# A new order of the turn on four engines, and the rounded half of the MLP's input written by ScalarE

**Profiler page.** The page is one execution under the profiler, slowest core; times in us unless marked ns, Lnnn a source line. Parts: engine busy times, 40 slices in busy tenths (PEclk is TensorE's granted clock), DMA queues, the critical chain, the costliest instruction groups (busy, mean ns, idle before and its releaser), DMA issues.

```text
span 311.6 us, 5688 instructions
## 1 busy us (share of the span) xinstructions
PE 279.9 (90%) x2036; PEld 262.5 (84%) x2036; DVE 217.1 (70%) x412; ACT 166.1 (53%) x296; POOL 115.6 (37%) x200
## 2 busy tenths in 40 slices
PE   2798998969699979997999989997999799979895
PEld 1697697869699979997999879997999799969794
DVE  1557876988869686768778776956696769557540
ACT  2263545816387437834684558452774384447271
POOL 5782357363430542146123712172314441321100
PEclk9999958979999999999999999997999999999999
DMA  6994203002100040004000410032000200000001
GB/s 185 427 405 169 89 15 115 1 2 91 34 2 0 2 126 34 0 0 125 34 0 0 108 51 0 0 83 76 0 0 0 67 2 0 2 34 1 2 34 36
DMA packets 9120, 18.33 MB, mean 59 GB/s; under 512 B 1169, under 2 KB 5521, under 8 KB 8722
## 3 DMA queue, kind: packets, MB, share of 16 engines
q1 hardware_dynamic: 8240, 17.19, 16.3%
q10 hardware_dynamic: 866, 0.95, 0.9%
HBM read 16.04 MB, written 2.10 MB: 58 GB/s over the span
## 4 chain that ended last, share of the span: by engine, by line
PE 70%; DVE 14%; POOL 6%; issue 4%; ACT 3%; DMA 1%; DVEq 0%; POOLq 0%; SPq 0%
PE ps L777 12%; PE ps L778 11%; PE ps L779 11%; PE ps L874 6%; DVE m_h L1253 5%; PE ps L902 5%; PE ps L838 5%; PE ps L894 5%; PE ps L851 3%; PE ps L886 3%; POOL sc L408 2%; PE ps L836 1%; DVE sf_l L1155 1%; PE ps L1020 1%; ACT sf_h L595 1%
## 5 line engine op out<-in xcount | busy, mean ns | idle before, releaser
L777 PE MATMUL ps<-m_h,w_h 128*128 128x256 f32 x128 | 38.9, 304 | 10.9 <-DVE m_l L1258 10.9
L443 POOL TENSOR_TENSOR soft<-soft,srec 128x640 f32<-128x640 f32 x16 | 20.4, 1276 | 74.9 <-DVE srec L1194 74.9
L777 PE MATMUL ps<-gl_h,w_h 128*128 128x256 f32 x128 | 37.5, 293 | 0.0
L778 PE MATMUL ps<-m_l,w_h 128*128 128x256 f32 x128 | 36.4, 284 | 0.0
L779 PE MATMUL ps<-m_h,w_l 128*128 128x256 f32 x128 | 36.3, 284 | 0.0
L779 PE MATMUL ps<-gl_h,w_l 128*128 128x256 f32 x128 | 36.2, 283 | 0.0
L778 PE MATMUL ps<-gl_l,w_h 128*128 128x256 f32 x128 | 36.2, 282 | 0.0
L777 PEld LDWEIGHTS ps<-m_h,w_h 128*128 128x128 f32 x128 | 24.7, 193 | 12.3 <-DVE m_h L1253 11.5
L641 ACT ACTIVATE late<-ps,small 128x256 f32<-128x256 f32 x64 | 26.7, 473 | 7.1 <-PE ps L779 7.1
L1263 DVE TENSOR_TENSOR gl_l<-late,gl_h 128x512 fp32r<-128x512 f32 x32 | 21.9, 687 | 10.3 <-ACT gl_h L644 10.3
L874 PE MATMUL ps<-vbd,pT 120*128 120x96 f32 (+1 forms) x192 | 25.5, 289 | 0.0
(11 more groups left out here) (239 smaller groups left out, 831.5 us busy)
## 6 DMA issues: line engine op xcount, KB each, us to landing
adj<-in_adj SPq DMA_DIRECT2D x8, 440.0 KB, 3.6
xT<-in_xT SPq DMA_DIRECT2D x8, 256.0 KB, 2.7
late<-in_wmod SPq DMA_DIRECT2D x1, 2048.0 KB, 14.8
x<-in_x SPq DMA_DIRECT2D x8, 256.0 KB, 3.3
stage<-in_w SPq DMA_DIRECT2D x2, 1024.0 KB, 6.0
out<-res SPq DMA_DIRECT2D x8, 256.0 KB, 2.1
const<-in_const SPq DMA_DIRECT2D x1, 688.0 KB, 9.9
stage<-in_wk SPq DMA_DIRECT2D x1, 512.0 KB, 7.8
```

The lines of the kernel that those rows point to most:

```text
L443: pool.tensor_tensor(soft[:, t], soft[:, t], srec[:, t].unsqueeze(2).broadcast_to([P, D * H, M]), ALU.mult).then_inc(probs_ready, 1)
L777: pe.matmul(out, wh, xh, start=first, stop=False, skip_group_check=True)
L778: pe.matmul(out, wh, xl, start=False, stop=False, skip_group_check=True)
```

**Timings so far.**

| | before |
|---|---|
| time, median of 3 runs | 316.0 us (313.41 to 317.36) |
| span of the profiled execution | 311.6 us (its own time was not listed apart from the three) |
| PE busy | 279.9 us (90%) |
| DVE busy | 217.1 us (70%) |
| ACT busy | 166.1 us (53%) |
| POOL busy | 115.6 us (37%) |
| stretch from 176.90 to 209.30, one turn | 32.40 us; PE 30.45, DVE 24.44, ACT 18.77, POOL 11.69 busy |
| the chain that ended last | PE 70%, DVE 14%, POOL 6% of the span; `m_h` copies (line 1253) 5% |
| m_h, the two copies of the turn at 176.88 | 2.81 us |

**Reference program.**

```python
# layer 0, for d in 0, 1 (the two directions of the adjacency)
self_feat = concat([v, q]) @ W_self.T + b_self
w = softmax(where(cond > 0, qh . kh / sqrt(dh), NEG) + label_bias)   # 16 heads, 20 keys
output = self_feat + sum_d (w @ kv) @ Wout[d] + bout[d]
y = v + relu(output)
# layer 1
y2 = y + gate_a * S5(ln(y) * (1 + scale_a) + shift_a)      # a complex scan along the sequence
m = (ln(y2) * (1 + scale_c) + shift_c) * (1 + scale_ff) + shift_ff
out = y2 + gate_ff * (gelu(m @ W1 + b1) @ W2 + b2)
```

**Patch.** The calls within `turn` are put into a new order on GpSimd, ScalarE, TensorE and VectorE. `mlp_input` on ScalarE reads PSUM twice and writes both `m_h` and `mt`; `mlp_high` on VectorE is gone, and `mlp_low` only subtracts. In `turn_bc` the first statistics of the last sample stand at its head; they stood at the end of the last full turn.

```diff
--- before.py
+++ after.py
@@ -477,17 +477,17 @@
                     .then_inc(gdu_ready, 1)
 
             def turn(un, ua, ub, uc):
+                rstd_of(ub, 0)
                 take_s5_params(ub)
-                take_mlp_params(ub)
-                take_gate(uc)
                 label_weights(ua)
                 key_blocks(ua)
-                rstd_of(ub, 0)
+                take_gate(uc)
                 skip_term(ub)
+                take_mlp_params(ub)
                 value_blocks(ua)
+                rstd_of(ub, 1)
                 probabilities(ua, 0)
                 probabilities(ua, 1)
-                rstd_of(ub, 1)
                 if un is not None:
                     x_parts(un)
 
@@ -624,7 +624,10 @@
                 act.wait_ge(lnt_ready[1], u + 1)
                 act.wait_ge(cur_f_s, u + 1)
                 waited(act, m_ls, KT * u)
+                waited(act, h_ready, FT // 2 * u)
                 for k in range(KT):
+                    act.activation(m_h[:, k], bank(B6, KT, N)[:, k], ACT.Identity, bias=cur_f[:, 2 + k:3 + k],
+                                   scale=cur_f[:, k:k + 1]).then_inc(m_hs, 1)
                     act.activation(mt[:, k], bank(B6, KT, N)[:, k], ACT.Identity, bias=cur_f[:, 2 + k:3 + k],
                                    scale=cur_f[:, k:k + 1]).then_inc(m_ready, 1)
 
@@ -661,25 +664,26 @@
                 act.activation(y2_kept[:], y2[:], ACT.Copy).then_inc(y2_copied, 1)
 
             def turn(un, ua, ub, uc):
+                gelus(uc, 0)
                 features_high(ua)
-                gelus(uc, 0)
+                s5_input(ub)
                 gelus(uc, 1)
+                gelus(uc, 2)
                 queries(ua, 0)
-                s5_input(ub)
+                keep_y2(uc)
                 queries(ua, 1)
-                gelus(uc, 2)
                 additive(ua)
-                keep_y2(uc)
                 gelus(uc, 3)
                 exponentials(ua, 0)
                 if un is not None:
                     label_float(un)
+                exponentials(ua, 1)
+                if un is not None:
                     tokens_high(un)
-                exponentials(ua, 1)
+                mlp_input(ub)
                 transposed(ua, 0)
                 mlp_output(uc)
                 transposed(ua, 1)
-                mlp_input(ub)
                 load_gelu_table(ub)
 
             def turn_bc(ub, uc):
@@ -961,33 +965,33 @@
                     .then_inc(vo_spread, 1)
 
             def turn(un, ua, ub, uc):
+                mlp_up(uc, 0)
                 rowsums(ua)
                 features(ua)
-                mlp_up(uc, 0)
+                mlp_up(uc, 1)
                 condition_part(ua)
-                mlp_up(uc, 1)
-                queries(ua, 0)
-                queries(ua, 1)
                 ln_transposes(ub, 0)
                 mlp_up(uc, 2)
+                queries(ua, 0)
+                s5_in(ub)
+                queries(ua, 1)
+                mlp_up(uc, 3)
                 additive(ua)
-                s5_in(ub)
-                mlp_up(uc, 3)
+                s5_out(ub)
                 scores(ua, 0)
-                s5_out(ub)
+                s5_transposes(ub)
                 scores(ua, 1)
-                s5_transposes(ub)
                 mlp_down(uc, 0, ua)
                 mlp_down(uc, 1, ua)
                 own_features(ua)
+                ln_transposes(ub, 1)
+                mlp_down(uc, 2, ua)
                 prob_transposes(ua, 0)
-                mlp_down(uc, 2, ua)
                 mlp_down(uc, 3, ua)
                 prob_transposes(ua, 1)
                 attend(ua, 0)
-                ln_transposes(ub, 1)
+                mlp_transposes(uc)
                 attend(ua, 1)
-                mlp_transposes(uc)
 
             def turn_bc(ub, uc):
                 mlp_up(uc, 0)
@@ -1246,15 +1250,11 @@
                 waited(dve, y2_copied, u)
                 dve.tensor_tensor(y2[:], bank(B6, NT, F), y[:], ALU.add).then_inc(y2_ready, 1)
 
-            def mlp_high(u):
+            def mlp_low(u):
                 waited(dve, h_ready, FT // 2 * u)
                 for k in range(KT):
+                    dve.wait_ge(m_hs, KT * u + k + 1)
                     dve.wait_ge(m_ready, KT * u + k + 1)
-                    dve.tensor_copy(m_h[:, k], mt[:, k]).then_inc(m_hs, 1)
-
-            def mlp_low(u):
-                for k in range(KT):
-                    dve.wait_ge(m_hs, KT * u + k + 1)
                     dve.tensor_tensor(m_l[:, k], mt[:, k], f32(m_h[:, k]), ALU.subtract).then_inc(m_ls, 1)
 
             def gelu_low(u, q):
@@ -1268,39 +1268,33 @@
                 dve.tensor_tensor(res[:], bank(B7, NT, F), y2_kept[:], ALU.add).then_inc(res_ready, 1)
 
             def turn(un, ua, ub, uc):
-                nonzero(ua)
                 statistics(ub, 0)
-                aggregate(ub, 0, lambda: features_low(ua))
+                aggregate(ub, 0, lambda: nonzero(ua))
+                normalize(ub, 0)
                 gelu_low(uc, 0)
-                normalize(ub, 0)
+                features_low(ua)
                 label_biases(ua)
                 gelu_low(uc, 1)
+                gelu_low(uc, 2)
                 scan(ub)
-                gelu_low(uc, 2)
+                if un is not None:
+                    label_counts(un)
+                gated(ub)
                 shift(ua, 0)
-                gated(ub)
-                sums(ua, 0)
-                shift(ua, 1)
-                gelu_low(uc, 3)
                 s5_residual(ub)
                 statistics(ub, 1)
-                aggregate(ub, 1, lambda: sums(ua, 1))
+                aggregate(ub, 1, lambda: gelu_low(uc, 3))
+                shift(ua, 1)
+                sums(ua, 0)
                 normalize(ub, 1)
-                if un is not None:
-                    label_counts(un)
-                if un is None:
-                    mlp_high(ub)
-                    mlp_low(ub)
-                    residual(ua)
-                    statistics(ua, 0)
-                    aggregate(ua, 0, lambda: None)
-                else:
-                    residual(ua)
-                    mlp_high(ub)
-                    mlp_low(ub)
+                sums(ua, 1)
+                mlp_low(ub)
                 result(uc)
+                residual(ua)
 
             def turn_bc(ub, uc):
+                statistics(ub, 0)
+                aggregate(ub, 0, lambda: None)
                 normalize(ub, 0)
                 gelu_low(uc, 0)
                 scan(ub)
@@ -1453,7 +1446,6 @@
             dve.wait_ge(high, at["w1"])
             dve.tensor_tensor(w1_l[:], w1[:], f32(w1_h[:]), ALU.subtract).then_inc(low_mlp, 1)
             residual(1)
-            mlp_high(0)
             mlp_low(0)
             all_turns(dve, turn, turn_bc, turn_c)
 
```

**Estimate beforehand.** TensorE was taken to bound the steady state, busy 30.4 of a turn's 32.4 us. Six turns of +3.3 - 2.1 gave +7 us, some 2 us came back, so +5: 321 us, range 310 to 329.

**Outcome.** Run time went up by 12.2%.

The changed kernel takes 355.04 us (median of four runs, 351.73 to 355.48) against 316.68 us before (median of four runs here, three in the table above): a ratio of 1.1217, 95% interval 1.1127 to 1.1308. It is 12% slower. Some executions of a kernel run one to a little over two per cent longer than the others, and the ratios and intervals in this document compare only the faster ones, while the medians are of all. The profiled execution took 355.45 us; its span is 353.7 us, against 311.6 us before.

What follows compares the result with a forecast made beforehand.

Steps and rivals of the forecast that it cites:

- What the change removes: In each steady-state turn, TensorE's waits on the MLP input's low half and the low features go: about 2.1 us.
- `own_features`, TensorE's matmuls on the features behind the second `shift`: In each turn, TensorE's 4.7 us of work would end before VectorE's 5.6 us through shift 1: about 1.0 us wait.
- The transposes of the second norm: In each turn they wait for sums 0 and normalize 1, stretched beside GpSimd's probabilities: about 1.6 us more.
- The transposes of the first norm: At the turn's head, GpSimd's 1.92 us label weights fall on normalize 0; after 0.3 us slack, about 0.7 us.
- The clock gives a little back: One clock dip behind a wait, about 1.6 us, counted with the first turn's start as some 2 us back.
- The first turn's shorter start: In the first turn, a shorter start, counted together with the clock dip as some 2 us back.
- The prediction's sum: Over six turns, +3.3 us of new waits less 2.1 removed gives +7 us; some 2 back leaves +5.

**Why the prediction was wrong.**

The prediction was 321 us, in a range of 310 to 329, for a change that took 355.04 us, 12% more than the 316.68 us before. Its sum pointed to a slower kernel, and it had the places of the new waits right. Two steps failed: the delay of the first transposes was mis-sized, and the clock was counted as a gain where it was the largest loss.

The main cause of the outcome: twice a turn the new order makes TensorE wait for VectorE's `normalize`, which now runs beside GpSimd's products (the second time it also stands behind `sums` 0), 3.1 us of idle time a turn, and TensorE's clock falls to half for some 3.6 us behind almost every one of these waits. A turn grew from 32.4 to 37.7 us. With only GpSimd's label weights and key blocks put back ahead of `rstd`, a turn took 33.9 us and the kernel 324.89 (one run); with `normalize` 1 moved ahead of `sums` 0 as well, 31.2 us and 313.44. With the waits left as they were but filled with useless matmuls, the clock held and a turn took 34.8 us.

- **What the change removes: about 2.1 us a turn, of the waits on the low half of the MLP's input and on the low features.** Right. With ScalarE's write alone, in the old order, a turn took 30.4 us, 2.0 less, and the kernel 301.97 us, a ratio of 0.9609 (0.9525 to 0.9693). In the changed kernel these waits are gone from the turns too, but what took their place is larger.
- **`own_features`, TensorE's matmuls on the features behind the second `shift`, wait about 1.0 us for it.** Right in kind; the trace shows 0.6 us a turn.
- **The transposes of the second norm wait about 1.6 us, behind `sums` 0 and a `normalize` that GpSimd's probabilities stretch.** Right in kind and size: `normalize` 1 took 1.59 us, and the transposes came about 1.6 us later than TensorE's work alone would have set (the MLP matmul behind them started at 193.07; `own_features` was through at about 191.05 and the transposes need 0.44).
- **The transposes of the first norm come about 0.7 us late, because GpSimd's label weights fall on `normalize` 0.** Mis-sized: they came about 2.4 us late (the matmul behind them started at 171.90; the work ahead of them was through at about 169.05 and they need 0.44). The prediction took one GpSimd product as the price and a stretch of about 1 us, from the row in which a 1.28 us product made `normalize` 1.67 us, and took off 0.3 us of slack. But two products follow each other there without a gap, 1.92 and 1.31 us, and one of VectorE's two instructions waited for each: 3.40 us instead of 0.74. The trace of before showed this very pattern: the same two products beside the two copies of `m_h`, and 2.81 us for copies of which the shortest takes 0.29. The prediction did not carry that over to `normalize`. There the label weights run from 176.35 to 178.27 us, and the copies and the second product stand so:

```profile
176.88 2.81 DVE L1253 CAST m_h<-mt 128x256 fp32r<-128x256 f32 x2
...
178.22 1.32 POOL L427 TENSOR_TENSOR kbd<-kh,const 128x640 f32<-128x640 f32 x1
```

- **The clock gives a little back (a dip of about 1.6 us in the trace of before that would go).** Wrong in sign, and the largest error. The prediction noted that the dip stood behind a wait, forecast 3.3 us of new waits a turn for the 2.1 that go, and still counted it as a gain. In the changed kernel the granted clock falls behind both waits of a turn, to a mean of 0.57 and 0.58 over four microseconds; only the first wait of the first turn left it at 1.00. With useless matmuls filling those waits, and VectorE as slow as ever, the clock stayed at 1.00 and a turn fell by 2.9 us, from 37.7 to 34.8. Over six turns that is some 17 us, half of the distance between forecast and measurement.
- **The first turn's shorter start gives some of the same 2 us back.** No gain showed: in the profiled execution the work ahead of the turns took 7.8 us longer (86.8 instead of 79.0 us). What made that so stays open; the last section says what is known.

The prediction's sum was +3.3 - 2.1 = +1.2 us a turn. With the first transposes at 2.4 instead of 0.7, `own_features` at 0.6 instead of 1.0 and 2.9 for the clock it would have been +5.4; the turn grew by 5.3.

**What to carry to other kernels.**

When calls are moved, look at what GpSimd will be doing beside each VectorE instruction from SBUF to SBUF, and count every GpSimd product that follows in its queue, not only the first. A wait of one or two microseconds on a busy TensorE may be paid twice: ask what the clock does behind it, and if the trace before shows a dip behind a wait, put a price on one behind each new wait of that length. A change of two parts is worth splitting before it is judged: here one part alone was 4% faster, and the other hid it.

**What the runs showed of the hardware.**

TensorE's clock fell after little idle time: waits of 1.24 and 0.83 us with two transposes between them were followed by about 3.6 us at 1.2 GHz, in five of the changed kernel's six turns. In the first turn, where they were 0.49 and 0.84 us, the clock stayed at 1.00. In the kernel before, six waits of 1.57 to 1.80 us left the clock at 1.00 five times; behind the one that ended at 212.93 it fell. Two of its stretches, each just behind such a wait (start:end, length, busy time of each engine, granted clock, DMA):

```profile
180.40:184.40 4.00, 3.73 (x29) 3.59 (x30) 2.45 (x7) 1.94 (x5) 0.26 (x2) 1.00 0.19 66
...
213.00:217.00 4.00, 4.00 (x21) 4.00 (x22) 1.55 (x5) 0.83 (x2) 0.00 (x0) 0.57 0.19 66
```

A wait of 0.6 us by itself, the one of `own_features` with both calls of `normalize` freed, left the clock at 1.00. And 17 useless matmuls in the first wait held it at 1.00.

The 7.8 us ahead of the turns stay open. The clock fell there at about 67 us, behind a wait of 2.4 us for the scan that the kernel before has as well. In the kernel before it was back at 1.00 from 70 to 75 us; in the profiled execution of the changed kernel it stayed at 0.50 until 92 us and rose soon after. With the waits of the later turns filled, and the same work ahead of them, it was back at 1.00 from 70 to 75 us (0.71 once more from 80 to 85) and the first mark, the end of the work ahead of the turns, came at 78.1 us. With GpSimd's products and `normalize` 1 moved, the profiled execution stood at 0.50 from 65 to 90 us and reached the first mark at 85.3; it took 316.03 us, and ten executions of that kernel ran from 311.04 to 317.87. So a long stretch at half clock also comes without the waits in the turns. What decides how long it lasts was not tried.
